# Order of ScalarE's and VectorE's programs in a software-pipelined attention loop, and the product with V issued in two halves

### Which function is being tuned?

```python
attn1 = softmax(einsum('bhqd,bhkd->bhqk', q1, k1) / scale)
attn2 = softmax(einsum('bhqd,bhkd->bhqk', q2, k2) / scale)
out = einsum('bhqk,bhkd->bhqd', attn1 - lam * attn2, v)
x = layernorm(x + out.transpose(0, 2, 1, 3).reshape(B, S, D) @ o_w.T)
g = silu(x @ w1q.T) * (x @ w3q.T)          # w1q, w3q, w2q: ternary weights
x = layernorm(x + g @ w2q.T)
```

### What was edited?

Three orders change; no instruction is added or taken away. TensorE issues the product with V in two halves, keys 0 to 511 as part 0 and keys 512 to 1023 as part 1 of its slot, where the whole of it was part 0. ScalarE copies the transposes of half a ahead of the exponential of half a. VectorE makes the coefficient ahead of the lower parts of the gate and of the attention output.

```diff
@@ values(pe, s, qn, part_)
-            for c in range(SC):
-                for h in range(G):
-                    last = nc.tensor.matmul(pv_bank[h * DH:(h + 1) * DH, :], v_st[:, c, h * DH:(h + 1) * DH],
-                                            mixT[:, (G * qn + h) % T_RING, c, :], start=c == 0, stop=c == SC - 1)
+        for c in range(part_ * SC // 2, (part_ + 1) * SC // 2):
+            for h in range(G):
+                last = nc.tensor.matmul(pv_bank[h * DH:(h + 1) * DH, :], v_st[:, c, h * DH:(h + 1) * DH],
+                                        mixT[:, (G * qn + h) % T_RING, c, :], start=c == 0, stop=c == SC - 1)
+        if part_:
             last.then_inc(pv_done, 1)
-        else:
             if s in Y_HALF:
@@ scalar_program(act)
             for a in range(2):
+                if 0 <= u - LAG < UNITS:
+                    evacuate(act, u - LAG, a)
                 if u < UNITS:
                     exponentials(act, u, a)
                 if a == 0:
                     scalar_take(act, u - 1)
-                if 0 <= u - LAG < UNITS:
-                    evacuate(act, u - LAG, a)
@@ vector_program(dve)
                 if a == 0:
                     between_halves(dve, u)
+                    if 1 <= u <= UNITS:
+                        invert(dve, u - 1)
+                        if u % G == 0:
+                            replicate(dve, u // G - 1)
                     if u - 2 in SLOT and SLOT[u - 2][0] == "hidden":
                         gate_lo(dve, u - 2, *SLOT[u - 2][1:])
                     if u - 2 in SLOT and SLOT[u - 2][0] == "pv":
                         take_o_lo(dve, SLOT[u - 2][1])
-                    if 1 <= u <= UNITS:
-                        invert(dve, u - 1)
-                        if u % G == 0:
-                            replicate(dve, u // G - 1)
```

### What did one profiled run look like?

How to read it: one execution, slowest core, us unless ns; L and a number is a source line. 1 busy time by engine, 2 the same in 40 slices (tenths; PEclk the granted TensorE clock), 3 DMA queues, 4 the chain that set the end, 5 groups by cost and what they waited for, 6 DMA issues and landing times.

```text
span 1286.6 us, 30573 instructions
## 1 busy us (share of the span) xinstructions
PE 1200.9 (93%) x11482; PEld 946.0 (74%) x11482; DVE 999.9 (78%) x1857; ACT 1011.0 (79%) x2009; POOL 974.8 (76%) x649
## 2 busy tenths in 40 slices
PE   9798999999989999789999999999999999998898
PEld 7687887788767678567777777777777777776653
DVE  3587788887988987668878888888888887888543
ACT  3587787877878878689879898898898898999430
POOL 1577787667888879688878888888888888888222
PEclk9899999899999999999999999999999999999899
DMA  8779878686695965926072716162633536160300
GB/s 259 221 207 261 236 189 227 203 221 180 188 284 182 230 214 165 298 62 157 26 173 59 165 50 161 51 153 71 141 99 82 133 74 149 47 145 13 112 1 34
DMA packets 134466, 190.50 MB, mean 148 GB/s; under 512 B 14384, under 2 KB 74800, under 8 KB 133936
## 3 DMA queue, kind: packets, MB, share of 16 engines
q1 hardware_dynamic: 134320, 188.55, 53.8%
HBM read 133.83 MB, written 54.66 MB: 147 GB/s over the span
## 4 chain that ended last, share of the span: by engine, by line
PE 57%; DMA 10%; DVE 10%; issue 10%; ACT 7%; SPq 5%; POOL 0%; ACTq 0%; POOLq 0%; DVEq 0%
PE psum L435 13%; PE psum L422 12%; PE psum L448 10%; PE psum L479 8%; DMA k_st<-qk_parts 6%; DVE nmax L817 4%; PE psum L529 4%; PE psum L516 4%; SPq L1214 3%; PE psum L587 3%; ACT e L643 2%; PE psum L504 2%; ACT mixT L651 2%; DMA qk_parts<-p_out_hi 2%; PE psum L598 1%
## 5 line engine op out<-in xcount | busy, mean ns | idle before, releaser
L817 DVE TENSOR_REDUCE nmax<-psum 128x1 f32<-128x1024 f32 x512 | 623.6, 1218 | 157.4 <-PE psum L435 155.6
L643 ACT ACTIVATE e<-psum,nmax 128x1024 f32<-128x1024 f32 x512 | 575.4, 1124 | 182.2 <-DVE nmax L817 178.5
L1095 POOL TENSOR_TENSOR e<-e 128x1024 f32<-128x1024 f32 x254 | 603.1, 2374 | 21.2
L1092 POOL TENSOR_SCALAR e<-e,coef 128x1024 f32<-128x1024 f32 x254 | 284.3, 1119 | 196.7 <-DVE coef L828 196.4
L435 PE MATMUL psum<-k_st,q_st 96*128 96x512 f32 x1024 | 368.2, 441 | 40.8 <-DMA k_st<-qk_parts 18.7
L448 PEld LDWEIGHTS psum<-ident,e 128*128 128x128 f32 x2048 | 250.6, 142 | 106.1 <-issue 51.4
L448 PE MATMUL psum<-ident,e 128*128 128x128 f32 x2048 | 316.0, 277 | 9.3 <-ACT mixT L651 6.3
L651 ACT ACTIVATE mixT<-psum 128x512 f32<-128x512 f32 x512 | 309.8, 606 | 2.8 <-PE psum L448 2.8
L435 PEld LDWEIGHTS psum<-k_st,q_st 96*128 96x128 f32 x1024 | 168.9, 193 | 93.1 <-DMA k_st<-qk_parts 25.6
L479 PE MATMUL psum<-mixT,v_st 128*32 128x128 f32 x4096 | 126.8, 276 | 0.5
L479 PEld LDWEIGHTS psum<-mixT,v_st 128*32 128x32 f32 x4096 | 109.2, 111 | 12.6 <-issue 7.1
(11 more groups left out here) (109 smaller groups left out, 1260.8 us busy)
## 6 DMA issues: line engine op xcount, KB each, us to landing
k_st<-qk_parts SPq DMA_DIRECT2D x180, 256.0 KB, 6.3
q_st<-qk_parts SPq DMA_DIRECT2D x192, 128.0 KB, 4.3
q_raw<-in_wff SPq DMA_DIRECT2D x48, 352.0 KB, 4.3
qk_parts<-p_out_lo SPq DMA_DIRECT2D x64, 256.0 KB, 3.3
qk_parts<-p_out_hi SPq DMA_DIRECT2D x64, 256.0 KB, 3.9
p_w_raw<-in_w SPq DMA_DIRECT2D x40, 256.0 KB, 4.2
v_st<-v_rows SPq DMA_DIRECT2D x16, 512.0 KB, 4.2
w_ternary<-q_tern SPq DMA_DIRECT2D x24, 176.0 KB, 4.3
```

The source lines that it names most:

```text
L643: nc.scalar.activation(e[:, n % E_RING, a, :], score_bank[a].rearrange("p b k -> p (b k)"), ACT.Exp, bias=nmax[:, a, n % 2:n % 2 + 1], acc ...
L817: nc.vector.tensor_reduce(nmax[:, a, n % 2:n % 2 + 1], score_bank[a], axis=AX.XY, op=ALU.max, negate=True).then_inc(maxed[a], 1)
L1092: nc.gpsimd.tensor_scalar(e[:, n % E_RING, 1, :], e[:, n % E_RING, 1, :], coef[:, n % SUMS:n % SUMS + 1], 1.0, ALU.mult, ALU.mult).then_in ...
L1095: nc.gpsimd.tensor_tensor(e[:, n % E_RING, 0, :], e[:, n % E_RING, 0, :], e[:, n % E_RING, 1, :], ALU.add).then_inc(blended_pool, 1)
```

### What were the times without the change?

| what | value |
|---|---|
| median of 3 runs (range) | 1289.16 us (1288.67 to 1292.57) |
| profiled execution, its own time | 1288.39 us |
| its span | 1286.6 us |
| TensorE (PE) busy | 1200.9 us, 93% |
| ScalarE (ACT) busy | 1011.0 us, 79% |
| VectorE (DVE) busy | 999.9 us, 78% |
| GpSimd (POOL) busy | 974.8 us, 76% |
| PE, DVE, ACT and POOL busy from 700 to 900 us | 192.24, 168.19, 178.77, 171.68 us |
| two small instructions of the coefficient (reciprocal, product), mean of one | 152 and 156 ns |
| granted TensorE clock | 0.981 |

### Did it help?

The edit saved 1.7% of the run time.

| kernel | median | runs | ratio to the kernel before, 95% interval |
|---|---|---|---|
| before | 1289.19 us | 4 | |
| after | 1269.93 us | 4 | 0.9832 (0.981 to 0.9855) |

The change makes the kernel 19.3 us, or 1.7%, faster. The profiled execution of the kernel after has a span of 1264.5 us, 22.1 us less than before, and granted TensorE clock 0.990, against 0.981. In one of the eight executions of the kernel before that were timed beside the last three experiments the launch took 3405.95 us; it is left out of every ratio, and the median of those executions, 1289.63 us with it, is 1289.56 us without it.

A forecast was written before the change was run, and what follows sets the result against it. TensorE, busy 96% in the attention loop, was taken to set the pace, now and then held by ScalarE or VectorE. 6 + 9 + 3 - 4 = 14 us, less some 3 for new waits, gave 11 us: 1278 us, range 1262 to 1295.

The forecast's parts named there:

- the 11 us of the sum: Whole kernel: gains of 6, 9 and 3 us less 4 us make 14 us, less some 3 us for new waits.
- The copy costs ScalarE nothing: Attention loop, ScalarE: transposes (0.63 us) and copy (0.59 us) fit behind scores into the maximum's 1.22 us, where ScalarE isn't behind.
- TensorE has little idle time to give back: TensorE in the attention loop: little idle time to return; the 6.3 us waiting for copies should go nearly whole, taken as 6.
- A third of the waits for exponentials and for the lower part of the attention output: TensorE's waits of 16.5 us for exponentials and 9.5 us ahead of projections: a third, 9 us, is gained.
- The product in two halves levels the supply of maxima: Product with V: one run of 1.96 us becomes two of about 1 us, levelling the supply of maxima; 3 us gained.
- The coefficient ahead of the lower parts costs 4 us: VectorE's order: about 0.3 us put ahead of the lower part over some waits costs at most 6 us, taken as 4.
- The strongest way to the other side: Where ScalarE is behind, exponentials come 0.59 us later and hold scores: about 35 us added, about 1310 us; slower, chance 0.21.
- 3 us for new waits: Whole kernel: an allowance of some 3 us, taken off the 14 us sum for waits that the change newly creates.

The follow-up runs named there:

- the last three experiments: Kernel before with ScalarE's copies earlier and product halves, 1271.30 us; with halves and coefficient's move, 1278.85 us; with the whole product moved to part 1, 1309.42 us.

### Why was the prediction right in direction and too small?

The measured 1269.93 us lies inside the predicted range of 1262 to 1295 us; the gain of 19.3 us is more than the 11 us of the sum. The main cause is that the order of work held TensorE in two ways, though its matmuls showed 93% busy: the transposes waited for copies that ScalarE did behind the exponentials, and the product with V stood in one long run. Each regrouping alone is worth about 11 us, and the coefficient's move nothing. With ScalarE's copies ahead of the exponentials alone the kernel took 1276.45 us (before: 1288.60), with the product with V in two halves alone 1277.76 us, with both 1271.30 us (before: 1289.63), and with the whole change 1269.93 us.

- *The copy costs ScalarE nothing, as it fits into the wait for the maximum.* It held. ScalarE's idle time ahead of exponentials fell from 178.5 to 82.8 us, with 59.1 us of new waiting ahead of copies, and the kernel became faster.
- *TensorE has little idle time to give back: 6.3 us for the copies.* This is the step that failed, a term read from the wrong row. The matmul row gave 6.3 us; the weight loads of the same transposes sat idle 51.4 us with no releaser named ("issue" in the profile) and 6.5 us under the copy's name. In 110 of 124 cases such a load started 0.11 or 0.12 us behind the end of a copy, and with the copies put ahead, and nothing else changed, the 51.4 us fell to 2.3 us. That order alone brought 12.2 us. Not all of the 51.4 us came back: part lay beneath running matmuls, the idle time ahead of the same loads for which no wait is listed rose from 48.2 to 67.5 us, and the loads of the scores waited 16 us longer for exponentials (25.1 to 41.2 us).
- *A third of the waits for exponentials and for the lower part of the attention output, 9 us, comes back.* It did not. The wait for exponentials rose from 16.5 to 22.3 us; that for the lower part fell from 9.5 to 7.5 us ahead of projections and from 9.3 to 5.6 us ahead of feed-forward products. Together that is about zero.
- *The product in two halves levels the supply of maxima, 3 us.* The size was too small: it brought 10.8 us alone. The mechanism fits, and is not shown. Two runs of 1.08 us in place of one of 1.96 us shortened VectorE's wait for scores from 155.6 to 145.0 us, ScalarE's for maxima from 178.5 to 160.0 us, and the unnamed idle time ahead of the transposes from 51.4 to 36.0 us. The product's own places between the scores became no shorter, the others did (2.12 to 2.06 us on average from 700 to 1090 us). But VectorE's wait for scores does not follow the time: with the whole change it was 156.9 us, and with the halves and the coefficient's move 166.9 us in a kernel that was still 10.8 us faster. With the whole product moved half a unit later instead, the kernel took 1309.42 us; that edit also left one place empty and put a wait for the lower part of the gate ahead of scores, so it does not rule out the delay by itself. How much is due to the shorter run, how much to the later second half, and how much to filling a place that held only one to three transposes, stays open.
- *The coefficient ahead of the lower parts costs 4 us.* Alone it cost 8.7 us, about 5 of which go with a lower granted clock. The rest, some 3 us, is near the 4 us, but little of it is the wait that the step named: ahead of projections that for the lower part of the attention output grew from 9.5 to 11.5 us, ahead of feed-forward products it stayed at 9.3 us. In the whole change it cost nothing measurable: 1269.93 us with it, ratio 0.9832 (0.981 to 0.9855), and 1271.30 us without it, ratio 0.9845 (0.9806 to 0.9884). ScalarE's order is not the reason, as the move was as free with the product in halves and ScalarE's order unchanged (1278.85 us with it, 1277.76 us without it). With the move alone the feed-forward products waited 14.5 us for the lower part of the gate (3.0 us before), with the halves beside it 0.2 us. Why the halves take that wait away was not tested.
- *The strongest way to the other side, exponentials that come later and hold the scores, 35 us.* The wait grew by 5.8 us, from 31 to 42 times, and its longest from 1.3 to 1.4 us. It was real and small, and the prediction's 3 us for new waits was near it. Its 35 us do not follow from its own condition either, which was 31 waits doubled in number and each 0.59 us longer: 62 waits of 0.53 + 0.59 us come to 70 us, or 53 us more than the 16.5 us of before.

The sum was 11 us and the measured gain 19.3 us. The two missing amounts are the copies' term (6 for what brought 12) and the halves' term (3 for what brought 11), against a term of 9 that brought nothing, a cost of 4 that did not come, and an overlap of the two parts of some 5 us (18.3 us together). That the forecast of 1278 us came within 8 us of the measured time is in part luck: without the 9 us that did not come, the same sum gives 2 us.

### What carries over to other kernels?

Where TensorE looks over 90% busy, read the idle time ahead of its weight loads too. "Issue" there can be a wait whose releaser is not named, as it was here in 110 of 124 cases: see in the timeline what ended just before. In an in-order program, put the work whose input is ready early into the wait for the work whose input comes late; here a copy of 0.60 us behind transposes of 0.60 us fitted into a maximum of 1.22 us. The Trainium skill, "Perfetto Trace Analysis", section "Optimization Strategy", says to look at the gaps on the engine in question, find the semaphore that it waits for there, and make that dependency start sooner or complete faster; the copies put ahead did just that (12.2 us). And try to share out a long run of one engine over the places between the steps that feed the others: here that brought 10.8 us, though the runs leave open which of its effects did it.

### What did the runs show of the hardware that was not expected?

The time of one and the same kernel moves with the granted TensorE clock. In 12 runs of the kernel before, the six with a clock of 0.984 or more took 1286.4 us on average at a mean clock of 0.985, the other six 1291.1 us at 0.980: which is some 9 to 10 us for 0.01. Between 50 and 1100 us the stretches in which the clock was low lie mostly ahead of 550 us. This is the line from 50 to 300, 300 to 550 and 550 to 1100 us (busy time of PE, PEld, DVE, ACT and POOL, then granted clock, share and rate of DMA), first of the kernel before:

```profile
50.00:300.00 250.00, 240.35 (x2067) 202.05 (x2066) 200.66 (x337) 194.69 (x374) 185.68 (x111) 0.96 0.77 216
300.00:550.00 250.00, 227.79 (x1835) 179.47 (x1833) 205.43 (x326) 198.40 (x383) 202.65 (x121) 0.99 0.74 218
550.00:1100.00 550.00, 523.05 (x5911) 416.57 (x5915) 456.84 (x936) 487.81 (x1004) 468.38 (x321) 0.99 0.44 105
```

then of the kernel with the coefficient's move alone:

```profile
50.00:300.00 250.00, 238.91 (x2050) 201.01 (x2049) 198.59 (x331) 193.32 (x370) 185.96 (x110) 0.96 0.76 215
300.00:550.00 250.00, 229.22 (x1828) 182.09 (x1826) 200.77 (x323) 192.25 (x370) 193.59 (x117) 0.97 0.72 212
550.00:1100.00 550.00, 517.70 (x5829) 413.97 (x5828) 458.21 (x933) 486.31 (x1005) 470.75 (x322) 0.99 0.44 108
```

then of the kernel after:

```profile
50.00:300.00 250.00, 238.97 (x2082) 200.27 (x2082) 202.52 (x339) 202.74 (x379) 188.82 (x113) 0.99 0.77 219
300.00:550.00 250.00, 229.82 (x1909) 182.85 (x1907) 205.54 (x333) 205.85 (x389) 205.58 (x124) 0.99 0.73 215
550.00:1100.00 550.00, 530.93 (x6068) 429.85 (x6067) 472.70 (x968) 507.65 (x1035) 481.55 (x328) 1.00 0.44 105
```

In the two profiled executions, before and after, the clock from 50 to 300 us was 0.96 and 0.99. By the figure above, 0.03 over 250 of 1287 us is an estimated 6 us, about as much as the 6.5 us that the profiled execution after gained ahead of 550 us. From there to about 1100 us, between the first and the last write of the lower part of y, it took 549.2 instead of 564.3 us; the 0.01 of clock is worth at most some 4 of these 15.1 us.

One fall of the clock in the kernel before, from 240 to 255 us:

```profile
240.00:245.00 5.00, 3.24 (x15) 2.12 (x14) 4.97 (x8) 4.19 (x9) 3.60 (x3) 0.89 0.38 144
245.00:250.00 5.00, 4.50 (x16) 3.27 (x15) 4.97 (x6) 4.12 (x8) 3.88 (x3) 0.50 0.88 267
250.00:255.00 5.00, 5.00 (x73) 3.93 (x72) 1.97 (x5) 5.00 (x9) 3.48 (x2) 0.58 0.22 83
```

and the kernel after at the same place:

```profile
240.00:245.00 5.00, 3.05 (x18) 2.12 (x17) 4.93 (x11) 4.56 (x10) 3.47 (x2) 1.00 0.51 189
245.00:250.00 5.00, 3.35 (x44) 2.41 (x44) 4.97 (x6) 4.31 (x7) 3.73 (x3) 1.00 0.79 251
```

In the kernel before, TensorE was busy 3.24 of 5 us, the clock fell to 0.50, and it rose again while TensorE was busy 4.50 and then 5.00 of 5 us. The Trainium skill, "TensorE: Matmul & The Clock Gate", section "Part 1: The HAM clock gate", says that the clock has two levels, 1.2 and 2.4 GHz, and that recent activity of the engine decides between them. The rows agree on the levels, as 0.50 is the lower and 1.00 the upper. On the activity they agree for the kernel before, while the kernel after was no busier there (3.05 and 3.35 of 5 us) and kept 1.00.

The runs of the kernel after had a mean clock of 0.986 (0.981 to 0.990), the 12 of the kernel before 0.983. By the figure above that difference is worth some 3 of the 19.3 us. At an equal clock the rest stays: at 0.986 the kernel after took 1270.68 us, the kernel before 1284.91 and 1288.52 us. Whether the higher clock followed from the smoother order or differed by chance, no run here can say.
